# Delta rule: key norms read off the diagonal of the key products, and lightning's closes put later

### What is the reference?

```python
q = l2norm(q); k = l2norm(k)            # x * rsqrt(sum(x * x, -1) + 1e-6)
k_beta = k * beta[..., None]
A = where(strict, -(k_beta @ k^T) * decay, 0)       # chunks of 64 positions
attn = solve_triangular(eye - A, eye, lower=True, unit_diagonal=True)
v_c = attn @ (v * beta[..., None])
attn_i = where(lower, q_i @ k_i^T * d_i, 0)
```

### What was edited?

In the delta stage KT and sqK are gone. KK is made behind T3 in place of behind X5, in a bank of its own, which R0 and R1 also use (`pairs_bank`, before `br`); so R0 of a unit waits for the masks of the next unit. VectorE has a new step, `own`: it multiplies KK's key half with the identity and sums the rows, which gives the keys' squared lengths. The transfer goes the other way round, from the paired order to the plain one, and GpSimd's `kc` reads the sums with no transfer between. `klen` is made one window later. The ring has 9 fills a window, before 11. In lightning the close of slot 0 stands behind slot 1's last scores.

```diff
@@ lightning, VectorE
                                .then_inc(s_ready[u], 1)
+                            if u == 1 and k == O0 - 1:
+                                close(turn, 0)
                         elif k == Y0:
...
-                            norm_stats(dve, ln[u], rs, sts, mvs, waiter[u], turn, TS)
...
-                            norm_apply(dve, ln[u], [y[u][:, t, :] for t in range(TS)], rs, mvs,
-                                       [rstd[u][:, t:t + 1] for t in range(TS)], turn, TS)
+                            if u == 1:
+                                close(turn, 1)
@@ delta
         def key_factors(pool, n, rows):
-            pool.wait_ge(usum_in, n * 64 + 64)
+            if n:
+                pool.wait_ge(squared["K"], n + 1)
+            else:
+                pool.wait_ge(usum_in, 64)
...
-            br = [m.ps("br"), by]
+            br = [pairs_bank, by]
...
                 "tensor":
-                    "X3+1 V0+2 T3+1 OT1 TT3+1 X4+1 OT0 T4+1 TT4+1 Y0 X5+1 KK+2 TT5+1 Y1 U0+1 Z1+2 QT+2 R0+1 K+3 X0+2 C0+1 Z0+2 X1+2 R1+1 "
-                    "TT0+2 KT+3 VT1+2 T1+2 TT1+2 C1+1 VT0+2 X2+2 Q+3 O+1 T2+2 TT2+2 V1+3",
+                    "X3+1 V0+2 T3+1 KK+2 OT1 TT3+1 X4+1 OT0 T4+1 TT4+1 Y0 X5+1 TT5+1 Y1 U0+1 Z1+2 QT+2 R0+1 K+3 X0+2 C0+1 Z0+2 X1+2 R1+1 "
+                    "TT0+2 VT1+2 T1+2 TT1+2 C1+1 VT0+2 X2+2 Q+3 O+1 T2+2 TT2+2 V1+3",
                 "scalar":
-                    "W sqQ+1 siV0+1 siV1+1 cK+2 uc1a uc1b z0+1 siK+2 ttc0+1 sqK+2 tic1+1 ttc1+1 cQ+2 sqO1 tic2+1 sqO0 ttc2+1 siQ+2 cV1+2 "
+                    "W sqQ+1 siV0+1 siV1+1 cK+2 uc1a uc1b z0+1 siK+2 ttc0+1 tic1+1 ttc1+1 cQ+2 sqO1 tic2+1 sqO0 ttc2+1 siQ+2 cV1+2 "
                     "tic3+1 cV0+2 ttc3+1 ogc1 ogc0 tic4+1 ttc4+1 ex+4 invc+1 uc0a+1 uc0b+1 z1+2",
                 "vector":
...
-                    "og1 tapV10+2 og0 xm4+1 tapV00+2 tapV11+2 tapV01+2 tapV12+2 xm5+1 acc0 tapV02+2 cur+5 att+2 acc1 mT+2 gcap+5",
+                    "og1 tapV10+2 og0 own+2 xm4+1 tapV00+2 tapV11+2 tapV01+2 tapV12+2 xm5+1 acc0 tapV02+2 cur+5 att+2 acc1 mT+2 gcap+5",
                 "gpsimd":
-                    "less+1 minus+1 qn+1 klen+2 rr1 rr0 w1+1 plus+1 kc+2 w0+1 F+2 Fs+2 gd+5",
+                    "less+1 minus+1 klen+1 qn+1 rr1 rr0 w1+1 plus+1 kc+2 w0+1 F+2 Fs+2 gd+5",
...
+                                if at(n - 2) > 0:
+                                    pe.wait_ge(rest_ready, at(n - 2, 4))
+                                keys_by_queries(pe, pairs_bank, j).then_inc(filled["KK"], 1)
...
                                 if what == "R0":
+                                    if n + 1 < ALL:
+                                        pe.wait_ge(mT_ready, at(n + 1))
+                                        pe.wait_ge(att_ready, at(n + 1))
...
+                            elif what == "own":
+                                prod = pairs_bank[:, :].rearrange("p (t k i) -> p t k i", t=TS, k=2)
+                                dve.wait_ge(filled["KK"], at(n))
+                                dve.wait_ge(squared["K"], at(n - 1))
+                                dve.tensor_tensor(own[:, :, :], prod[:, :, 0, :], eye[:, :].unsqueeze(1).broadcast_to([P, TS, SEQ]), ALU.mult)\
+                                   .then_inc(own_ready, 1)
+                                dve.wait_ge(own_ready, at(n))
...
+                                dve.tensor_reduce(usum[j][:, :].rearrange("p (b k) -> p k b", b=2),
+                                                  own[:, :, :].rearrange("p (k b) i -> p k b i", b=2), AX.X, ALU.add).then_inc(squared["K"], 1)
```

More of the change, by code:

```diff
@@ L386, in _, with close @@
             def _(dve):
+                def close(turn, u):
+                    rs, sts, mvs = ([a[u][:, t, :] for t in range(TS)] for a in (r, st, mv))
+                    norm_stats(dve, ln[u], rs, sts, mvs, waiter[u], turn, TS)
+                    if turn * 16 > 0:
+                        dve.wait_ge(stored[u], turn * 16)
+                    norm_apply(dve, ln[u], [y[u][:, t, :] for t in range(TS)], rs, mvs,
+                               [rstd[u][:, t:t + 1] for t in range(TS)], turn, TS)
                 dve.wait_ge(turn_in, 32)
@@ L412, in _ @@
                                    .then_inc(ln[u].r, 1)
-                            rs, sts, mvs = ([a[u][:, t, :] for t in range(TS)] for a in (r, st, mv))
-                            norm_stats(dve, ln[u], rs, sts, mvs, waiter[u], turn, TS)
-                            if turn * 16 > 0:
-                                dve.wait_ge(stored[u], turn * 16)
-                            norm_apply(dve, ln[u], [y[u][:, t, :] for t in range(TS)], rs, mvs,
-                                       [rstd[u][:, t:t + 1] for t in range(TS)], turn, TS)
+                            if u == 1:
+                                close(turn, 1)
             @block.gpsimd
@@ L1795, in stage_delta @@
         F, Fs = (m.sb(n, [P, REP, TS, SEQ]) for n in ("F", "Fs"))
-        ring = [m.ps(f"ring{j}") for j in J]
-        KK_RING = 1
+        pairs_bank = m.ps("pairs")
         ring_filled = {f: m.sem(f"filled_{f}") for f in ("K", "Q", "V0", "V1", "KT", "QT", "KK", "Z0", "Z1", "VT0", "VT1")}
@@ L1849, in key_sums, with key_lengths @@
                       .then_inc(usum_in, 16)
+        def key_lengths(sp, j):
+            for v in range(2):
+                for b in range(2):
+                    sp.dma_start(sums[j][b * SEQ:b * SEQ + SEQ, 0, 2 * v:2 * v + 2], usum[j][v * SEQ:v * SEQ + SEQ, 2 * b:2 * b + 2])\
+                      .then_inc(usum_in, 16)
         def key_factors(pool, n, rows):
-            pool.wait_ge(usum_in, n * 64 + 64)
+            if n:
+                pool.wait_ge(squared["K"], n + 1)
+            else:
+                pool.wait_ge(usum_in, 64)
             pool.tensor_tensor(knrmu[:, :], usum[n % 2][:, :], eps6[:, :].broadcast_to([P, TS]), ALU.add).then_inc(knrmu_ready, 1)
@@ L1998, in stage_delta @@
             held = number["pairs", 0, 0] % RING
-            bank = [ring[KK_RING] if k == held else ring[1 - KK_RING] if k == (held + 1) % RING else m.ps(f"bank{k}") for k in range(RING)]
+            bank = [pairs_bank if k == held else m.ps(f"bank{k}") for k in range(RING)]
             def place(event):
@@ L2325, in stage_delta @@
             eye16 = m.sb("eye16", [P, SEQ], BF16)
-            kq2, o2 = m.sb("kq2", [P, 2, N]), m.sb("o2", [P, REP, N])
+            q2, o2 = m.sb("q2", [P, N]), m.sb("o2", [P, REP, N])
+            own = m.sb("own", [P, TS, SEQ])
             zs = [m.sb(f"zs{j}", [P, TS, REP, DH]) for j in range(UNITS)]
@@ L2346, in stage_delta @@
             blank = m.sb("blank", [P, Rows.WIDTH])
+            ring = [m.ps(f"ring{j}") for j in J]
             bx, btt, by = m.ps("bx"), m.ps("btt"), m.ps("by")
@@ L2349, in stage_delta @@
             bu = [m.ps(f"bu{h}") for h in range(REP)]
-            br = [m.ps("br"), by]
+            br = [pairs_bank, by]
+            own_ready = ring_filled["KT"]
             ln = NormSems(m, "")
@@ L2373, in stage_delta @@
                 "sync":
-                    "wV0+2 tV1+2 gl+6 tV0+2 wo+1 wK+3 zw+2 tK+3 dma+3 fill+3 wQ+3 tQ+3 wV1+3",
+                    "wV0+2 tV1+2 gl+6 tV0+2 wo+1 wK+3 zw+2 tK+3 dma+2 fill+3 wQ+3 tQ+3 wV1+3",
                 "tensor":
-                    "X3+1 V0+2 T3+1 OT1 TT3+1 X4+1 OT0 T4+1 TT4+1 Y0 X5+1 KK+2 TT5+1 Y1 U0+1 Z1+2 QT+2 R0+1 K+3 X0+2 C0+1 Z0+2 X1+2 R1+1 "
-                    "TT0+2 KT+3 VT1+2 T1+2 TT1+2 C1+1 VT0+2 X2+2 Q+3 O+1 T2+2 TT2+2 V1+3",
+                    "X3+1 V0+2 T3+1 KK+2 OT1 TT3+1 X4+1 OT0 T4+1 TT4+1 Y0 X5+1 TT5+1 Y1 U0+1 Z1+2 QT+2 R0+1 K+3 X0+2 C0+1 Z0+2 X1+2 R1+1 "
+                    "TT0+2 VT1+2 T1+2 TT1+2 C1+1 VT0+2 X2+2 Q+3 O+1 T2+2 TT2+2 V1+3",
                 "scalar":
-                    "W sqQ+1 siV0+1 siV1+1 cK+2 uc1a uc1b z0+1 siK+2 ttc0+1 sqK+2 tic1+1 ttc1+1 cQ+2 sqO1 tic2+1 sqO0 ttc2+1 siQ+2 cV1+2 "
+                    "W sqQ+1 siV0+1 siV1+1 cK+2 uc1a uc1b z0+1 siK+2 ttc0+1 tic1+1 ttc1+1 cQ+2 sqO1 tic2+1 sqO0 ttc2+1 siQ+2 cV1+2 "
                     "tic3+1 cV0+2 ttc3+1 ogc1 ogc0 tic4+1 ttc4+1 ex+4 invc+1 uc0a+1 uc0b+1 z1+2",
@@ L2388, in stage_delta @@
             LAG = {what: lag for words in ORDER.values() for what, lag in words}
-            READ_BY = {"K": "tap", "Q": "tap", "V0": "tap", "V1": "tap", "KT": "squares", "QT": "squares", "KK": "att",
+            READ_BY = {"K": "tap", "Q": "tap", "V0": "tap", "V1": "tap", "QT": "squares",
                        "Z0": "zs", "Z1": "zs", "VT0": "v", "VT1": "v"}
@@ L2422, in stage @@
                 return at(n, 2 * len(STAGES), 2 * STAGES.index(name) + half + 1)
-            MADE = [(what, 0) for what in ("K", "Q", "V0", "V1", "KT", "KK", "cK", "cQ", "cV0", "cV1", "siK", "siQ", "sqK", "kc", "F", "Fs", "gd", "gcap", "dma")]
+            MADE = [(what, 0) for what in ("K", "Q", "V0", "V1", "KK", "cK", "cQ", "cV0", "cV1", "siK", "siQ", "own", "kc", "F", "Fs", "gd", "gcap", "dma")]
```

(44 more changed lines are left out.)

### What does the profiler show before the change?

How to read it: one execution, slowest core, us unless ns; L and a number is a source line. 1 busy time by engine, 2 the same in 40 slices (tenths; PEclk the granted TensorE clock), 3 DMA queues, 4 the chain that set the end, 5 groups by cost and what they waited for, 6 DMA issues and landing times. The chain is left out here.

```text
span 3604.4 us, 96172 instructions
## 1 busy us (share of the span) xinstructions
PE 3283.6 (91%) x37252; PEld 2279.9 (63%) x37252; DVE 2374.3 (66%) x4722; ACT 1946.5 (54%) x5217; POOL 2055.8 (57%) x3021
## 2 busy tenths in 40 slices
PE   9999799898999999999999999999988777588786
PEld 6777566565777777777777777767755444355455
DVE  5555577346778878877878778788757654244334
ACT  1111366335666777667776677667645545245452
POOL 3333577544666666666666666666654544455554
PEclk9999899998999999999999999999998878799998
DMA  2000653101111121111121112111125442455556
GB/s 83 16 15 15 151 128 88 41 6 52 50 51 41 49 61 51 42 51 49 52 60 42 50 47 54 50 51 51 33 49 130 117 126 83 158 167 173 163 162 237
DMA packets 229548, 278.88 MB, mean 77 GB/s; under 512 B 58501, under 2 KB 187337, under 8 KB 224489
## 3 DMA queue, kind: packets, MB, share of 16 engines
q1 hardware_dynamic: 208604, 237.11, 23.9%
q0 software_dynamic: 18432, 34.96, 2.8%
q10 hardware_dynamic: 2060, 0.67, 0.1%
HBM read 162.39 MB, written 125.83 MB: 80 GB/s over the span
## 5 line engine op out<-in xcount | busy, mean ns | idle before, releaser
L2558 PE MATMUL gd_ring<-gd_xT,gd_w_first 128*128 128x512 f32 x1008 | 497.9, 616 | 0.7 <-DVE gd_cb_Q L1829 0.7
L1693 POOL DMA_INDIRECT ytok<-exp_arena,exp_cur x256 | 250.3, 978 | 205.8 <-ACT exp_arena L1603 132.5
L2869 DVE TENSOR_TENSOR head_Xs<-head_bx,gd_join 128x512 bf16<-128x512 f32 x320 | 219.9, 687 | 81.5 <-PE head_bx L2593 81.5
L2567 PE MATMUL gd_ring<-gd_w_first,gd_xT 128*128 128x256 f32 x1024 | 258.2, 395 | 3.0 <-PEq L2023 3.0
L2676 PE MATMUL head_by<-head_wo,head_ogT 128*128 128x256 f32 x1016 | 254.9, 394 | 6.6 <-DVE rows_xc L2902 0.2
L1829 DVE SCALAR_TENSOR_TENSOR gd_cb_V<-gd_ring,gd_conv_taps,gd_cb_V 128x504 f32<-128x504 f32 x378 | 259.1, 727 | 0.7 <-ACT gd_cb_V L2707 0.7
L2558 PEld LDWEIGHTS gd_ring<-gd_xT,gd_w_first 128*128 128x128 f32 x1008 | 171.7, 190 | 135.1 <-issue 131.5
L1224 DVE TENSOR_REDUCE cf_top<-cf_near 128x4 f32<-128x1024 f32 x128 | 155.2, 1222 | 88.1 <-remote 57.1
L2567 PEld LDWEIGHTS gd_ring<-gd_w_first,gd_xT 128*128 128x128 f32 x1024 | 186.0, 191 | 35.5 <-DVE gd_cb_V L1829 3.3
L2676 PEld LDWEIGHTS head_by<-head_wo,head_ogT 128*128 128x128 f32 x1016 | 183.6, 190 | 37.0 <-DVE rows_xc L2902 13.6
L2750 ACT CAST head_Tt<-head_btt 128x512 bf16<-128x512 f32 x320 | 194.3, 607 | 16.9 <-PE head_btt L2601 15.7
(11 more groups left out here) (438 smaller groups left out, 9336.1 us busy)
## 6 DMA issues: line engine op xcount, KB each, us to landing
xbuf<-head_blank SPq DMA_DIRECT2D x64, 552.0 KB
exp_arena<-xbuf SPq DMA_DIRECT2D x64, 552.0 KB
ytok<-head_blank SPq DMA_DIRECT2D x64, 256.0 KB
hold_place<-scan SPq DMA_DIRECT2D x60, 256.0 KB, 4.6
moe_w<-moe_w SPq DMA_DIRECT2D x32, 384.0 KB
hold_place<-qd SPq DMA_DIRECT2D x48, 192.0 KB
hold_place<-kd SPq DMA_DIRECT2D x48, 192.0 KB
gd_w_first<-gd_w SPq DMA_DIRECT2D x64, 128.0 KB, 2.5
```

The source lines that it names most:

```text
L1693: pool.indirect_dma_start(ytok, bass.IndirectOffsetOnAxis(ap=cur[i % AHEAD][s][:, b:b + 1], axis=0), y[i % RESULTS][s][:, b, :], None, bou ...
L2558: last = pe.matmul(b[:, :], w[:, c, FEAT[what]], xT[:, c, n % UNITS * N:n % UNITS * N + N], start=c == 0, stop=c == DC - 1)
L2567: last = pe.matmul(b[:, i * D:i * D + D], xT[:, c, rows], w[:, c, FEAT["Z"]], start=c == 0, stop=c == DC - 1)
L2869: dve.tensor_tensor((Ti if a == 0 else Xs)[:, :, :], bx[:, :].rearrange("p (q i) -> p q i", i=SEQ), join[:, a, :].unsqueeze(1).broadcast_t ...
```

### What were the times without the change?

| | |
|---|---|
| median of 3 | 3615.93 us (3608.58 to 3623.72) |
| the profiled execution | 3606.3 us, span 3604.4 us |
| TensorE matmul busy | 3283.6 us (91%), 37252 instructions |
| VectorE busy | 2374.3 us (66%), 4722 |
| ScalarE busy | 1946.5 us (54%), 5217 |
| GpSimd busy | 2055.8 us (57%), 3021 |

### Faster or slower?

The edit cost 5.2% of the run time.

The changed kernel takes 3804.23 us (median of 4, 3790.39 to 3818.02), the kernel before 3614.51 us (median of 4, 3608.58 to 3623.72): a ratio of 1.0522, 95% interval 1.047 to 1.0574. The change costs 190 us where 33 were forecast (38 lost, 5 given back).

A forecast was written before the change was run, and what follows sets the result against it. The prediction took TensorE to bound the delta stage: +0.85 - 0.25 = +0.6 us a unit, times 64 = +38 us, with 5 us given back in lightning, making 3,649 us, range 3,600 to 3,672.

The forecast's parts named there:

- the squares and the transfer of the sums: Delta stage: ScalarE's four squares and the sums' transfer were claimed to be off TensorE's path, so no time was counted.
- The moved products: Delta stage, keys' products behind level 3: level 4 chain pushed back about 1.0 us, in sum +0.85 us a unit.
- The removed transposes: Delta stage, four key transposes, 0.64 us of TensorE: only about 0.25 us a unit gained, the rest becomes a wait.
- VectorE's two passes: Delta stage: two new VectorE passes, about 0.7 us together, run while TensorE is still at the displaced work.
- Lightning's later closes: Lightning stage: VectorE's wait for GpSimd leaves the scores' path; 5 of TensorE's 14 us idle are given back.
- The way to the other side that was named: Delta stage: moved products fall into waits, transposes save 0.5 us a unit; with lightning 3,580 us; faster by over 0.5%: 0.16.

### Why was the prediction wrong, and where it was right?

The change cost 190 us (3614.5 to 3804.2 us); 33 were forecast, at 3,649 us, and the time lies far above the range of 3,600 to 3,672. The main cause is the transfer of the keys' squared lengths. SyncE issues it up to 16.5 us after its sums are ready, behind reloads of weights and taps that wait for later work, and in 30 of the 64 units TensorE then stands still for it. With nothing changed but the transfer's place in SyncE's list, the kernel took 3664.3 us: 140 of the 190 us went away.

**The step that failed: "the squares and the transfer of the sums weren't on TensorE's path."** It was true of the kernel before, and was carried over to the kernel after. The forecast had TensorE alone bound the stage and gave SyncE's list no term. The change makes three things different. The sums come later, from the keys' products in place of the transposes ahead of them. The transfer now carries the lengths with which VectorE scales the values; before, it fed only GpSimd's factors, and VectorE's lengths needed no transfer. And SyncE's list takes it for the unit two ahead in place of three (`dma+2` for `dma+3`, a line that the diff above leaves out), still behind the reloads. Before, it waited there for its sums, 35 times in 1,000 us, and left with them. Now the sums are ready first, and the transfer waits for the reloads: that of the keys' weights can't start before TensorE has got to the next projection of the keys. In a unit of 35.4 us the trace shows the sums at 1656.9, the issue at 1673.4, GpSimd's lengths at 1679.8 and TensorE idle for 4.40 us until VectorE had emptied the bank that its next projection writes. Over the kernel TensorE waited 98 us so, 30 times. The clock added to it: after such a wait the granted clock was 0.68 on average for 5 us, and the projection took 3.56 in place of 1.96 us. One group of projection products sums to 529 us in the changed kernel, and to 497 with the transfer sooner.

The Trainium skill (DMA: Bandwidth & Descriptors, Issuing engines are not separate DMA queues) says that starting transfers from several engines saves only the sequencer's time to start them, usually small beside the transfer itself. Here starting was not small beside the transfer: the four pieces took 2.42 us to issue, of 5.10 us from the first start to GpSimd's reading them. Both are small beside the 16.5 us, which are waits of the list ahead of them, and these decided.

**The moved products: the mechanism was right, the size a little low.** The forecast gave +0.85 us a unit: 1.0 us pushed onto the inversion's chain, of which small waits take up 0.1, and 0.1 to 0.2 us back. These terms add up to 0.7 to 0.8, so the 0.85 doesn't follow from them. With constant lengths in place of the computed ones and no transfer, the products' new place against the old one made 29.33 against 28.21 us a unit: +1.12. The small waits took up nothing: level 4's product came 1.02 us later, as long as the products take to issue. At the place that they left, TensorE idled 0.88 us for VectorE's mask, and the products behind that mask gained only 0.07 us (1.35 us behind the last level's product before, 1.28 after). With the transfer in time the whole change costs 29.29 - 28.41 = 0.88 us a unit, where 0.6 were forecast, and its 3664.3 us lie inside the range: the forecast of a slower kernel rests on this step, which holds without the late transfer.

**The removed transposes: right.** 0.25 us a unit were forecast of 0.64 us of TensorE, the rest to become a wait for ScalarE's copy. A unit without the late transfer showed 0.23 us at that spot; the run with constant lengths and the products in the old place gained 0.20 us a unit in all. No run took out the transposes alone.

**VectorE's two passes, which make the sums: right.** 0.7 us were estimated, hidden behind TensorE; they took 0.83 us, and VectorE waited 0.30 us for TensorE after them. Leaving them out together with the transfer moved the time from 3664.3 to 3657.9 us, and the single times of the two kernels overlap.

**Lightning's later closes: right in size.** 5 us were forecast. TensorE's idle time in the first 290 us fell from 14.4 to 8.8 us, and the delta stage's first scaling started at 877.3 us in place of 881.8; over the four kernels that hold this part it started at 874.8 to 880.0. No run changed lightning alone.

**The way to the other side that was named**, the transposes saved whole and the moved products free, didn't happen in any run. The late transfer was on the same side as the forecast and four times as large, and no term priced it.

Against the 3608.8 us of the kernel before that ran beside the experiments, the steps between the four kernels are: 140 us for the late transfer, 6 for VectorE's passes and the transfer in time (no more than noise), 65 for the place of the products, and 16 gained by the rest, 195 us together. Against the 3614.5 us of the first measurement the change costs 190; the two figures for the kernel before differ by 6 us.

### What carries over to other kernels?

When a step moves in time, go through the list of every engine that serves it, the one that only issues transfers included: in this kernel a transfer behind waits for later work left 16 us late, though it took 2.4 us to issue. Ask of each small transfer when its input is ready, what stands ahead of it, and when its user needs it; put it ahead of whatever waits for something later. And before products are taken out of a place, look whether they were filling another engine's latency: here they cost 1.1 us a unit in the one other place that was tried, and left no wait in the old one.

### What was not expected of the hardware?

In the changed kernel a wait of 4.4 us on TensorE for the late transfer made a unit 6.2 us longer (35.4 us against 29.2): the mean granted clock of the 5 us after it was 0.68. In a second such stretch, after a wait of 2.66 us, it was 0.66, and that unit was 4.4 us longer. Waits of 0.9 us for VectorE's mask in every unit cost no clock: with the transfer sooner and these waits left, the granted clock stayed at 1.00 from 1500 to 2500 us.
